# Latent queries: the last product of each output over 64 rows, in opposite halves of the array

## What was changed

The high part of the `was` weights now stands in rows 64 to 127 and the low part in rows 0 to 63; `wrs` stays as it was (high in rows 0 to 63). The last product of each output, that with `qlbl`, takes only the 64 rows in which the weight's high part stands: rows 0 to 63 for the rotary output, rows 64 to 127 for the latent output. The product of the two low parts is thereby left out. The loops are turned over: per column half, first the four full products of the rotary bank, then the four of the latent bank, then the two 64-row products one after the other. Both semaphore counts are raised at the end of the call, where the rotary one was raised half way through.

```diff
@@ absorbed_high (ScalarE)
-                act.copy(was[0:QB, 8 * m:8 * m + 8, :],
+                act.copy(was[QB:P, 8 * m:8 * m + 8, :],
                          ps[0:QB, bank + 1, :].rearrange("p (h c) -> p h c", h=8)).then_inc(s_absorbed_high, 1)
@@ absorbed_low (VectorE)
-                dve.tensor_tensor(was[QB:P, r, :], ps[0:QB, bank + 1, :].rearrange("p (h c) -> p h c", h=8),
-                                  was[0:QB, r, :], ALU.subtract).then_inc(s_absorbed_low, 1)
+                dve.tensor_tensor(was[0:QB, r, :], ps[0:QB, bank + 1, :].rearrange("p (h c) -> p h c", h=8),
+                                  was[QB:P, r, :], ALU.subtract).then_inc(s_absorbed_low, 1)
@@ queries(q) (TensorE)
-                for bank, (wh, wl, ws) in ((ybank(q), (wrh, wrl, wrs)), (xbank(q), (wah, wal, was))):
-                    for i in range(2):
-                        r = slice(4 * q + 2 * i, 4 * q + 2 * i + 2)
-                        o = ps[:, bank, TOK * i:TOK * i + TOK]
+                for i in range(2):
+                    r, c = slice(4 * q + 2 * i, 4 * q + 2 * i + 2), slice(TOK * i, TOK * i + TOK)
+                    for bank, (wh, wl, ws) in ((ybank(q), (wrh, wrl, wrs)), (xbank(q), (wah, wal, was))):
+                        o = ps[:, bank, c]
                         three(o, (block(wh, r), block(wl, r)), (qlah[:], qlal[:]), True, False)
                         pe.matmul(o, block(ws, r), qlbh[:], start=False, stop=False)
-                        mm = pe.matmul(o, block(ws, r), qlbl[:], start=False, stop=True)
-                    mm.then_inc(s_queries, 1)
+
+                    rope_mm = pe.matmul(ps[:, ybank(q), c], block(wrs[0:QB], r), qlbl[0:QB, :], start=False, stop=True)
+                    lat_mm = pe.matmul(ps[:, xbank(q), c], block(was[QB:P], r), qlbl[QB:P, :], start=False, stop=True)
+                rope_mm.then_inc(s_queries, 1)
+                lat_mm.then_inc(s_queries, 1)
```

## The program it belongs to

```python
q = _rms_norm(x @ wq_a.T, q_norm_w) @ wq_b.T          # 192 latent columns -> 32 heads x (128 + 64)
q_nope, q_pe = (q[..., :QK_NOPE], q[..., QK_NOPE:])
q_pe = _apply_rope(q_pe, cos, sin)
kv_up = _rms_norm(kv_c, kv_norm_w) @ wkv_b.T          # 64 latent columns -> 32 heads x (128 + 128)
k_nope, v = (kv_up[..., :QK_NOPE], kv_up[..., QK_NOPE:])
scores = (jnp.einsum('bshd,bthd->bhst', q_nope, k_nope) + jnp.einsum('bshd,btd->bhst', q_pe, k_pe)) * scale
```

## Where the time went without the edit

| what | value |
|---|---|
| time, median of 3 runs | 385.33 us (379.66 to 387.13) |
| profiled execution: its time, its span | 381.03 us, 378.9 us |
| TensorE products / weight loads, busy | 351.9 us (93%) / 300.2 us (79%) |
| VectorE busy | 244.6 us (65%) |
| ScalarE busy | 118.8 us (31%) |
| mean granted TensorE clock | 0.995 |
| 304 to 308 us (calls 2 and 3): TensorE, VectorE busy | 4.00, 3.50 us |
| 320 to 324 us (calls 6 and 7): TensorE, VectorE busy | 4.00, 3.93 us |

### One profiled run, no edit

How to read it: one execution, slowest core, us unless ns; L and a number is a source line. 1 busy time by engine, 2 the same in 40 slices (tenths; PEclk the granted TensorE clock), 3 DMA queues, 4 the chain that set the end, 5 groups by cost and what they waited for, 6 DMA issues and landing times.

```text
span 378.9 us, 6450 instructions
## 1 busy us (share of the span) xinstructions
PE 351.9 (93%) x2366; PEld 300.2 (79%) x2366; DVE 244.6 (65%) x578; ACT 118.8 (31%) x247; POOL 97.7 (26%) x84
## 2 busy tenths in 40 slices
PE   7999978889999999999999999798999799869995
PEld 5799967788999998898898988797777795526583
DVE  4964356757765757847757676444676757894446
ACT  0432222132232222222243234642325424362310
POOL 4754711221131131211301546753000000321000
PEclk9999998999999999999999999999999999999999
DMA  7998344620540631531571589989949300610001
GB/s 231 385 260 194 86 130 135 170 90 24 138 138 30 159 124 50 132 111 55 126 224 56 128 294 350 183 296 403 290 156 413 144 2 2 231 48 0 2 0 55
DMA packets 29337, 57.25 MB, mean 151 GB/s; under 512 B 9600, under 2 KB 13312, under 8 KB 28032
## 3 DMA queue, kind: packets, MB, share of 16 engines
q1 hardware_dynamic: 28304, 56.50, 48.4%
q10 hardware_dynamic: 1008, 0.41, 0.4%
HBM read 37.11 MB, written 4.06 MB: 109 GB/s over the span
## 4 chain that ended last, share of the span: by engine, by line
PE 70%; DVE 18%; DMA 4%; issue 3%; ACT 2%; SPq 2%; POOL 1%; DVEq 0%; ACTq 0%
PE ps L1103 45%; PE ps L1212 7%; DVE pr L895 4%; PE ps L1231 4%; PE ps L1362 3%; DVE small L874 3%; DMA kt<-klat 2%; PE ps L1214 2%; PE ps L1271 1%; PE ps L1344 1%; DVE outT L859 1%; DMA wst<-in_wkT 1%; PE ps L1289 1%; POOL wvl L464 1%; DVE wkl L803 1%
## 5 line engine op out<-in xcount | busy, mean ns | idle before, releaser
L451 POOL TENSOR_TENSOR hl<-raw,hh 128x512 fp32r<-128x512 f32 x28 | 36.0, 1285 | 132.6 <-DVE hh L782 132.6
L639 ACT COPY pt<-ps 128x512 f32<-128x512 f32 x32 | 18.7, 585 | 93.2 <-PE ps L1214 90.9
L1103 PE MATMUL ps<-wvh,hh 128*128 128x384 f32 x128 | 44.1, 344 | 1.3 <-ACT v L591 1.2
L1103 PE MATMUL ps<-wvl,hh 128*128 128x384 f32 x128 | 43.0, 336 | 0.0
L1103 PE MATMUL ps<-wvh,hl 128*128 128x384 f32 x128 | 42.9, 335 | 0.0
L1103 PE MATMUL ps<-hh,wkh 128*128 128x512 f32 x96 | 38.7, 403 | 1.7 <-POOL hl L451 1.2
L913 DVE COPY pt<-ps 32x128 f32<-32x128 f32 x32 | 8.9, 278 | 48.2 <-PE ps L1214 48.2
L1103 PE MATMUL ps<-hh,wkl 128*128 128x512 f32 x96 | 37.8, 393 | 0.0
L1103 PE MATMUL ps<-hl,wkh 128*128 128x512 f32 x96 | 37.7, 393 | 0.0
L1103 PE MATMUL ps<-kt,qc 96*128 96x272 f32 x192 | 32.7, 307 | 5.1 <-DMA kt<-klat 5.1
L620 ACT ACTIVATE pr<-ps,small 128x544 f32<-128x544 f32 x32 | 22.9, 715 | 38.2 <-DVE small L875 38.2
(11 more groups left out here) (197 smaller groups left out, 762.8 us busy)
## 6 DMA issues: line engine op xcount, KB each, us to landing
raw<-in_ctxT SPq DMA_DIRECT2D x32, 256.0 KB, 4.3
wo<-in_wob SPq DMA_DIRECT2D x4, 2048.0 KB, 7.8
kt<-kst SPq DMA_DIRECT2D x16, 384.0 KB, 3.9
kt<-kst SPq DMA_DIRECT2D x16, 256.0 KB, 3.9
wq<-in_wqT SPq DMA_DIRECT2D x3, 1024.0 KB, 13.3
woxr<-in_woxT SPq DMA_DIRECT2D x3, 1024.0 KB, 9.3
wqb<-in_wqbn SPq DMA_DIRECT2D x1, 3072.0 KB, 10.2
kt<-kst SPq DMA_DIRECT2D x16, 128.0 KB, 3.6
```

Of the source, the lines that this page charges most:

```text
L451: pool.tensor_tensor(hl[par][:, k, :], raw[:, k, :], hh[par][:, k, :], ALU.subtract).then_inc(s_ctx_low, 1)
L639: act.copy(pt[:], ps[:, B_PT, :]).then_inc(s_probsT, 1)
L1103: mm = pe.matmul(o, w, m, start=first and i == 0, stop=last and i == 2)
```

## Timing with the edit

New time over old: 1.0076, so slower.

The changed kernel takes 384.82 us (median of 12 runs, 381.18 to 389.33), the kernel before, run beside it, 381.91 us (median of 12 runs, 379.66 to 387.13; the 385.33 us above are the first three of them). The ratio is 1.0076 with a 95% interval of 1.0043 to 1.011: slower by 0.76%, or 2.9 us (1.6 to 4.2).

The account below looks back on a forecast made before the run. TensorE was taken to set the pace at first, then VectorE up to the second latent scores. Half overlap (-0.5 us) and the late rotary signal (+1.1) gave about +0.6 us of 385; forecast 385.0 us, range 380.5 to 388.0.

Parts of the forecast that it names:

- TensorE sets the pace in calls 1 to 4: Query products: TensorE starts a 256-column product every 0.12 us; calls 1 to 4 hold eight pairs, gaining at most 0.96 us.
- the pairs would overlap by about half: Last 64-row products of each column half: partly simultaneous in different array rows, expected gain 0.5 us.
- the sum: Whole kernel: -0.5 us from overlap plus 1.1 us from the later rotary signal, about +0.6 us of 385.
- the way to a slower kernel: Array stalls between 128 and 64 rows: sixteen changes at 0.09 us, no overlap, 1.4 + 1.2, giving 388.0 us.
- the late signal moves VectorE's row of work: Call 5's rotary multiply starts 0.96 us later with full overlap, 1.2 without; second latent scores follow; 1.1 in the forecast.
- calls 5 to 7 gain nothing: Before the second latent scores: TensorE arrives early and stands 1.15 us waiting for VectorE, so overlap there saves nothing.
- gain and loss about cancel: Overlap gain against later VectorE start: -0.96 + 0.96 = 0 if pairs fully overlap, +1.2 us if they do not.
- the forecast of 385.0: Whole kernel time: 385.0 us, range 380.5 to 388.0, with 0.95 for within 2%.

## Looking back

### Why the prediction was wrong

The main cause of the slower kernel is that the array does not make the passage from products over 128 rows to products over 64 rows and back for free: the step into a 64-row pair took 0.21 us, the step out 0.31 and the next one 0.22, against 0.12 for a step between 128-row products, while the overlap of the two products saved one step of 0.12. That is about 0.26 us lost for each pair, 1.90 us in calls 1 to 4. With each 64-row product alone between full ones, twice as many such passages and nothing saved, the same calls took 15.66 us in place of 9.76, and the kernel was 9.3 us slower (7.2 to 11.4). The second cause is the rotary signal at the end of a call: VectorE stood 1.59 us for call 5, and the second latent scores came 1.53 us later; with the new order but 128-row products they came 1.10 us later.

Here the Trainium skill, page "TensorEngine Tiling (Array Packing)", section "Key Properties", says that a change of the tiling mode, not just of the tile, drains the engine. The traces agree as far as they go; they show the longer steps and not the draining itself: the steps grew at the passages only, and with the pairs of a call next to each other, as many 64-row products and half the passages, the four calls took 10.32 us in place of 11.66. The same section says that tiles can work in parallel; the two products of a pair started within 0.01 us, and with both in one row half the four calls took 12.57 us.

Point by point:

- That TensorE sets the pace in calls 1 to 4, at 0.12 us a step, was right: the 1.90 us came at once on the way to the first latent scores.
- That the pairs would overlap by about half, a gain of 0.5 us there, failed on both sides. They overlap wholly, and the gain is more than eaten by the passages, for which the sum held nothing. This is the step that made the sum wrong: -0.5 us was forecast and +1.90 measured.
- The prediction had seen a price for a change of shape: in the trace of before, the step from the 128-row products into the latent scores took 0.21 us in place of 0.12. It used it only as the way to a slower kernel: sixteen changes at 0.09 us, no overlap and 1.2 us for the late signal, 388.0 us. The way in did cost these 0.09 us, but the way out cost 0.19 and the step behind it 0.10 more, 0.38 us for each pair. That the 388.0 us, 2.7 over its base, came near the measured 2.9 is luck: for the eight pairs of calls 1 to 4 it set 1.4 us where 8 x 0.38 is 3.0, and no overlap where 8 x 0.12 = 0.96 us were saved, and the two errors partly cancel.
- That the late signal moves VectorE's row of work and with it the second scores was right, and so was its size: about 1.1 us stood in the sum, and with the new order but 128-row products it was 1.10; in the changed kernel, whose call 5 is slower itself, it was 1.53. When VectorE got other work to do in that time, and the products took 128 rows, the time was that of before (1.000, 0.996 to 1.004).
- That calls 5 to 7 gain nothing was right. Most of what the passages cost TensorE there did not show either: it still waited 1.30 us before the second scores.
- That gain and loss about cancel was wrong because there was no gain: 1.90 + 1.53 = 3.43 us by the traces, 2.9 us (1.6 to 4.2) by the times. That the measured 384.82 us lies next to the forecast of 385.0 is luck too: the forecast stood on a base of 385.33 us, the median of only three runs, and the median of twelve was 381.91. The sum of about +0.6 us would have been 382.5 on that base.

What stays open: with the new order but 128-row products the times gave +3.1 us (1.4 to 4.7), where its trace from call 1 to the second scores explains 1.1. That trace lost 1.6 us more around 341 to 346 us at a granted clock of 0.66, behind the second scores, and the changed kernel's trace lost as much at the same place. Over all its twelve runs the mean granted clock was 0.9848, over the 23 of before beside it 0.9879; by that, an estimate, a lower clock would make 0.0031 x 382 = 1.2 us of the missing 2.0, but the clocks of single runs scatter too widely to secure it. What brings the low clock is not settled. TensorE had been busy for 5.80 of the 9 us ahead of it in the changed kernel's trace; with both products of a pair in one row half it had been busy for 5.57 of 8.7 us there, and in the trace of before for 4.81 of 8, and in these two the clock stayed at 1.00. Late scores alone do not bring it: the second scores were later still with both products in one row half (+4.46 us from call 1 on, against +1.10), and its trace has no low clock there.

### What to carry to other kernels

Halving the rows of a single product inside a run of full products cost more here than the product itself, 0.38 us against a step of 0.12: look in the trace for the steps around any change of tile shape, count all three of them (in, out and the one behind), and group small products so that many share one passage. By these numbers, an estimate, four pairs behind one another would be the first to pay (4 x 0.12 against 0.38); no run had more than two. When a loop is turned over so that outputs finish together, ask which engine had been reading the first of them early; give it other work ahead of that read, or keep the early signal.

### What the runs showed of the hardware

- Going into 64-row products took a step of 0.21 us, going out 0.31, and the first full product behind was followed after 0.22 us, against 0.12 between full products; behind two 64-row products or pairs that ran one after the other, the way out took 0.21.
- In four forms the way in and out cost the same 0.38 us above steps of 0.12: one product alone, one pair side by side (0.21 + 0.31 + 0.22 - 3 x 0.12), two pairs in a row (0.20 + 0.23 + 0.21 + 0.22 - 4 x 0.12) and two products in one row half (0.21 + 0.22 + 0.21 + 0.22 - 4 x 0.12).
- Between full products a weight load starts one step ahead of its product (300.01 and 300.13 us in the changed kernel's trace); at a change between 128 and 64 rows it starts with it (299.59 and 299.60, 299.91 and 299.91).
- Two 64-row products in one row half were 0.22 us apart when the first stood right behind full products, two in opposite halves at most 0.01.
- The granted clock was 0.57 on the mean from 340 to 344 us in the changed kernel's trace, so most of that time at 1.2 GHz, and 1.00, 2.4 GHz, in the same work in the trace of before; a clock loss of 1.6 us is more than half of the whole effect measured here.
